# Other PSUM banks for the y transposes of a fused MetaFormer block, and other waits in front of two groups of transposes

## What was changed

The y transposes write banks 0 and 1 and no longer banks 2 and 3, and `gate_y` reads them there. They no longer wait for the readers of banks 2 and 3 (`m3_free`); inside the loop they wait for ScalarE's copy of the result out of the same bank (`res_free[k]`), and ahead of the loop for nothing but the gather. `weights_by_experts`, the next writer of bank 1, waits for the gating of the y (`y_gated`) in place of the result's copies, except in the last step, where there is no y; there it waits for the copies as before.

```diff
-            def y_by_channels(b, hf):
+            def y_by_channels(b, hf, result_before=False):
                 pe.wait_ge(gathered[hf].sem, gathered[hf].at(b + 1, 0))
                 for k in range(KC):
-                    pe.wait_ge(m3_free[k].sem, m3_free[k].at(2 * b + hf - 1, 2))
-                    transpose_tiles(bank[2 + k], lambda i: xtm[:, TPH * hf + i, k * P:(k + 1) * P]).then_inc(
+                    if result_before:
+                        pe.wait_ge(res_free[k].sem, res_free[k].at(2 * b + hf - 1, 0))
+                    transpose_tiles(bank[k], lambda i: xtm[:, TPH * hf + i, k * P:(k + 1) * P]).then_inc(
                         y_full[k].sem, 1)
...
-            def weights_by_experts(v, par):
+            def weights_by_experts(v, par, ahead):
                 pe.wait_ge(w3_ready.sem, w3_ready.at(v, 1))
                 pe.wait_ge(x3l_ready[1].sem, x3l_ready[1].at(v, 1))
-                for k in range(KC):
-                    pe.wait_ge(res_free[k].sem, res_free[k].at(v, 0))
+                if ahead:
+                    pe.wait_ge(y_gated.sem, y_gated.at(v + 1, KC))
+                else:
+                    pe.wait_ge(res_free[1].sem, res_free[1].at(v, 0))
+                    pe.wait_ge(res_free[0].sem, res_free[0].at(v, 0))
                 transpose_tiles(bank[1][0:3 * PART, :],
...
-                weights_by_experts(v, par)
+                weights_by_experts(v, par, ahead)
...
                 result_by_channels(v, par, ahead)
                 if y_ahead:
-                    y_by_channels(b + 1, hf)
+                    y_by_channels(b + 1, hf, True)
...
                     dve.wait_ge(y_full[k].sem, y_full[k].at(v, 1))
-                    dve.tensor_tensor(z[:, k, :], bank[2 + k][:, :], rg[:, KC + k, hf * HALF:(hf + 1) * HALF],
+                    dve.tensor_tensor(z[:, k, :], bank[k][:, :], rg[:, KC + k, hf * HALF:(hf + 1) * HALF],
                                       ALU.mult).then_inc(y_gated.sem, 1)
```

## What the kernel has to compute

```python
x = x + _L0_conv_ref(_ln_c(x), ...)      # block 1: mixer
t = _to_tokens(x)                        # tokens x channels
t = t + _L0_ffn_ref(_ln_t(t), ...)       # block 2: experts
return _from_tokens(t, x)

# mixer
xz = silu(einsum('oc,bchw->bohw', in_proj_w, x) + in_proj_b)
x_ssm, res, gate = split(xz, 3, axis=1)
xf = silu(depthwise_conv3(x_ssm))                  # over the tokens
...                                                # permute, selective scan, permute back -> y_h
y = y_h.reshape(Bsz, d_inner, H, W)
y = y * silu(gate) + res
return silu(einsum('oc,bchw->bohw', out_proj_w, y) + out_proj_b)

# experts, E = 8, every one of them computed for every token
gate_logits = softmax(x @ gate_w + gate_b)
weights = gate_logits * (gate_logits >= 0.1);  weights /= sum(weights)
for e in range(E):
    out = out + weights[:, e:e + 1] * (x @ expert_w[e] + expert_b[e])
```

## Where the time went without the edit

| what | us |
|---|---|
| median of 3 runs | 1038.72 (1037.44 to 1042.02) |
| time of the profiled execution | 1042.02 |
| its span in the profile | 1040.2 |
| PE busy over the span | 924.8 (89%) |
| PE busy in 665 to 730 us (two steps) | 64.67 of 65.00 |
| DVE busy in the same stretch | 52.15 |
| ACT busy in the same stretch | 22.28 |
| granted TensorE clock there | 1.00 of full speed |

### Profiler output for the unedited kernel

One profiled execution on the slowest core, in us unless ns is written; L12 is line 12 of the kernel. 1 busy time (PEld: TensorE's weight loads), 2 busy tenths in 40 slices (PEclk: granted clock), 3 DMA queues, 4 the chain that ended last, 5 costly groups with the idle time before them and its releaser, 6 DMA issues.

```text
span 1040.2 us, 15638 instructions
## 1 busy us (share of the span) xinstructions
PE 924.8 (89%) x4658; PEld 717.2 (69%) x4658; DVE 751.8 (72%) x2003; ACT 534.3 (51%) x1036; POOL 484.1 (47%) x549
## 2 busy tenths in 40 slices
PE   4998999998766877676679999999999999999997
PEld 3887888876444554444467778777787777877776
DVE  5678778552766777675558778787787877878875
ACT  2787777766787888775423333333333333333330
POOL 2166578757677777887371323413234232340000
PEclk8999999987687888887889999999999999999999
DMA  5235675476263434543340131401314013140001
GB/s 165 97 102 177 184 189 169 129 174 173 69 149 117 131 106 133 158 128 96 129 163 24 43 136 40 162 25 46 131 40 161 25 47 130 41 161 20 20 1 41
DMA packets 63689, 110.07 MB, mean 106 GB/s; under 512 B 18538, under 2 KB 44436, under 8 KB 60564
## 3 DMA queue, kind: packets, MB, share of 16 engines
q1 hardware_dynamic: 54388, 90.23, 27.3%
q0 software_dynamic: 7168, 18.03, 6.5%
q10 hardware_dynamic: 2080, 1.19, 0.7%
HBM read 61.51 MB, written 47.92 MB: 105 GB/s over the span
## 4 chain that ended last, share of the span: by engine, by line
PE 62%; POOL 16%; DVE 6%; DMA 5%; issue 5%; ACT 3%; SPq 1%; ACTq 0%; POOLq 0%; DVEq 0%
PE bank L1405 34%; POOL sm L713 10%; PE bank L1137 6%; PE bank L1341 5%; PE bank L1314 4%; PE bank L1369 2%; PE bank L1147 2%; PE bank L1265 2%; DMA score_scratch<-score 1%; PE bank L1353 1%; DMA bc_scratch<-r 1%; DVE kbd L1816 1%; PE bank L1197 1%; DMA xin<-rows_scratch,turn 1%; DMA bl<-bc_scratch 1%
## 5 line engine op out<-in xcount | busy, mean ns | idle before, releaser
L781 POOL TENSOR_TENSOR ssm<-ssm,rg 128x512 f32<-128x512 f32 x30 | 35.1, 1193 | 257.3 <-DVE ssm L1875 257.3
L769 POOL DMA_INDIRECT xtm<-y_scratch,idxu x112 | 111.0, 991 | 76.3 <-DVE idxu L1867 45.4
L1405 PE MATMUL bank<-wexph,xhl 128*128 128x512 f32 x512 | 144.1, 403 | 0.5 <-DVE xf L1981 0.5
L713 POOL TENSOR_TENSOR sm<-sm,rg 128x512 f32<-128x512 f32 x96 | 122.6, 1277 | 46.4 <-DVE rg L1801 34.5
L1405 PE MATMUL bank<-wexph,cr 128*128 128x512 f32 x512 | 143.2, 401 | 0.0
L1405 PEld LDWEIGHTS bank<-wexph,xhl 128*128 128x128 f32 x512 | 93.2, 188 | 23.1 <-DVE xf L1981 2.3
L1405 PEld LDWEIGHTS bank<-wexph,cr 128*128 128x128 f32 x512 | 93.4, 188 | 21.9 <-DVE ysb L1981 1.7
L1801 DVE TENSOR_TENSOR rg<-rg,bank 128x512 f32<-128x512 f32 x112 | 72.4, 680 | 28.6 <-PE bank L1265 18.0
L946 ACT ACTIVATE rg<-dists,aown 128x512 f32<-128x512 f32 x128 | 81.7, 720 | 0.0
L1405 PE MATMUL bank<-wexpl,xhl 128*128 128x512 f32 x256 | 80.7, 396 | 0.0
L1405 PE MATMUL bank<-wexpl,cr 128*128 128x512 f32 x256 | 80.4, 395 | 0.0
(11 more groups left out here) (308 smaller groups left out, 2094.7 us busy)
## 6 DMA issues: line engine op xcount, KB each, us to landing
xin<-in_x SPq DMA_DIRECT2D x16, 1024.0 KB, 5.3
res_gate_scratch<-rg SPq DMA_DIRECT2D x16, 1024.0 KB, 10.6
rg<-res_gate_scratch SPq DMA_DIRECT2D x8, 2048.0 KB
y_scratch<-ysb SPq DMA_DIRECT2D x16, 512.0 KB, 2.9
out<-stage SPq DMA_DIRECT2D x16, 512.0 KB, 2.8
rows_scratch<-stage SPq DMA_DIRECT2D x8, 580.0 KB, 7.0
bc_scratch<-r SPq DMA_DIRECT2D x16, 288.0 KB, 4.2
rows_scratch<-xr SPq DMA_DIRECT2D x6, 580.0 KB, 8.6
```

What stands on the lines that cost most here:

```text
L713: pool.tensor_tensor(total, bc(dskip[:, :], 1, ST) if s == 0 else total, new, ALU.add).then_inc(summed.sem, 1)
L769: pool.indirect_dma_start(out=xtm[:, t, h * P:(h + 1) * P], out_offset=None, in_=y_d[b // GB].rearrange("q p s c -> (q p s) c"), in_offset ...
L1405: last = pe.matmul(bank[4 + i][:, :], x_[:, k, i * P:(i + 1) * P], w[:, 2 * ep * KC + k:2 * ep * KC + k + KC + 1:KC, :], start=(n + k == 0 ...
```

## Expected

The prediction took TensorE to set the pace in the final stage, so a wait there lengthens each step: 14 steps of 0.55 us, 7.7 us on 1038.7, give 1046.4 us, between 1041.5 and 1049.5, with a 0.84 chance of slower.

## On the chip

Change in run time: +0.66%.

The changed kernel is slower: 1048.22 us median (1041.81 to 1049.66) against 1039.63 (1035.57 to 1045.76) for the kernel before in the same set, 13 runs each; the ratio is 1.0066 with a 95% interval of 1.0047 to 1.0086, which is +6.9 us (+4.9 to +8.9) on 1039.6. The two medians are 8.6 us apart; the ratio is not their quotient, and both differences lie in the interval. The span of the profiled execution went from 1040.2 to 1044.4 us.

What follows compares the result with a forecast made beforehand.

Steps and rivals of the forecast that it cites:

- what it removes is worth nothing: Final stage, y transposes: the old wait for VectorE's first softmax operation was met at 752.52 us, before the load at 754.50.
- the gating wait in front of the weights' transposes costs nothing: Softmax weights' transposes: the gating they newly wait for is over at 756.86 us, while TensorE comes to them at 758.0.
- The size of the raw wait: In front of the y transposes: waiting for ScalarE's result copies makes the y weight loads 0.63 to 0.66 us later.
- 8.4 us at most: Upper figure for the whole loop: 14 steps of the final stage at 0.6 us each.
- the hand-over back from ScalarE to TensorE: From the end of ScalarE's result copy to the y weight load: taken as 0.1 us, like the way there.
- nearly nothing is absorbed: Behind the y transposes: gating moves back 0.2 to 0.6 us and the output projection moves with it, so the delay stays.
- nothing later in the step shows slack on TensorE: Rest of the step: TensorE has no later idle time that could take up the delay.
- the strongest way to the other side: Weight loads hide most of the wait, gating and projection slip less; a step grows under 0.2 us, time about 1040.5.
- The sum: Whole loop: 14 steps at 0.55 us each, 7.7 us added to 1038.7, giving 1046.4 us.

## Review

### Why the prediction was right, and which of its terms were off

The forecast was slower, by 14 steps of 0.55 us or 7.7 us on the 1038.7 of the three runs at hand, to 1046.4 us. The changed kernel measured 1048.22 us, and the runs put the difference at +6.9 us, +0.66%. The direction and the mechanism were right; the cost of a step was put too high.

**The cause.** TensorE now waits, in front of the y transposes, for ScalarE to copy the result out of the two banks that it has just filled, and that wait is the whole cost of the change. With this wait alone added to the kernel before, and no bank changed, the kernel took 1045.8 us, 1.0056 (1.0033 to 1.0079) of the time before, and its step grew from 32.36 to 32.80 us; the changed kernel has 32.74. With all of the change kept, but one expert group (1.4 us in the chain) moved between the result transposes and the y transposes, the step was 32.36 again and the time 0.998 (0.9959 to 1.0) of before. The same move on the kernel before gave 1.0008 (0.9987 to 1.003), with the step at 32.36.

The wait itself is a bank's hand-over. The Trainium skill, "PSUM — Partial Sum Buffer", section "PSUM bank collisions raise a hardware error", says that the chip neither arbitrates nor stalls when two engines meet on one bank, and that semaphores should guard PSUM by bank in the simple version. So the y transposes into the result's banks need a wait like this one, and without it they would also overwrite a result that ScalarE has not copied yet; no run here let two engines meet on a bank.

**That what it removes is worth nothing** was right. The later of the two old waits, for VectorE's first softmax operation, had been met 2 us before the y weight load (752.52 against 754.50 us), and the y transposes followed the result transposes without a gap.

**That the gating wait in front of the weights' transposes costs nothing** was right: alone in the kernel before it left the step at 32.36 us.

**The size of the raw wait** was sized close. It was worked out as 0.63 to 0.66 us and taken as 0.55 for safety. (The "8.4 us at most" that the forecast gave for 14 steps used 0.6 and not these; they make 8.8 to 9.2.) The chain shows 0.58 (2.33 us for what took 1.75), the first y weight load starts 0.57 later. What the estimate had too high was the hand-over back from ScalarE to TensorE: it took 0.1 us from the way there, and in the changed kernel the chain has 0.04 between the copy's end and the y transposes. The Trainium skill, "TensorE: Matmul & The Clock Gate", section "Step-by-step: what each phase is for", says that weight loads can be pulled ahead of matmuls in flight. Before the change the trace agrees: the first y load starts at 754.50, while the result transposes run until 754.76, and its matmul at 754.60. Now they start together, at 755.96 and 755.97. Pulling the load ahead does not hide the wait, since the load waits too: it has 0.55 us of idle time in front of it, put down to ScalarE's copy.

**That nearly nothing is absorbed**, and that nothing later in the step shows slack on TensorE, was the step that was wrong. Of the 0.58 us 0.26 come back at the output projection, which takes 2.84 us in place of 3.07 and has no 0.03 in front of it. That leaves 0.32, and the step grows by 0.38. The other 0.06 are for the most part in the expert group behind the y transposes: in every other step it takes 2.89 to 2.93 us in the changed kernel and 2.79 to 2.81 in the rest and before; why is open. These are the chain's lines for the projection, before the change:

```profile
761.66 0.48 PE bank L1394 x4
762.13 0.03 issue
762.16 3.07 PE bank L1341 x12
```

and the lines of the two timelines for VectorE's low part of z (the gated y, which the projection takes in a high and a low part, and whose low part it waits for), and for the projection's first weight loads, before and then after the change:

```profile
760.74 1.29 DVE L1881 TENSOR_TENSOR xhl<-ssm,xhl 128x512 fp32r<-128x512 f32 x2
762.16 0.77 PEld L1341 LDWEIGHTS bank<-xhl,wouth 128*128 128x128 f32 x4 [0.23 <-issue]
```

```profile
761.97 1.29 DVE L1885 TENSOR_TENSOR xhl<-ssm,xhl 128x512 fp32r<-128x512 f32 x2
763.39 0.76 PEld L1342 LDWEIGHTS bank<-xhl,wouth 128*128 128x128 f32 x4
```

The prediction read the 0.03 of "issue" as all the time that TensorE waited for VectorE's low part of z. But before the change the weight load for the projection stood idle for 0.23 us, and the projection then took 3.07 us where it takes 2.84 when it is not kept waiting: here a late load shows in the length of the group behind it and only to 0.03 as a gap in front of it. In the changed kernel TensorE comes to the projection 0.60 us later, VectorE's low part only 0.34 later (it starts at 760.74 before and at 761.97 after, less the 0.89 by which the changed kernel is later at this place of its profile), so 0.26 of the old wait disappear, and nothing is left of it. The low part slips less because the gating that feeds it starts only 0.20 later, the low end of the 0.2 to 0.6 that the forecast had allowed. Before the change the gating began 0.35 us behind VectorE's last softmax operation, at 755.57, though the fourth y transpose had ended at about 755.20 (estimated as 754.60 + 3 x 0.11 + 0.27); so the y had 0.37 us to spare there, and of its delay of 0.57 only 0.20 reach VectorE. The other 0.14 come in behind the gating, where a pair of VectorE's sums over the expert results takes 1.00 us in place of 0.87. With the wait hidden by the moved expert group, the idle time of the projection's load is back: 3.3 us over 12 steps, and 3.0 over 11 with the same move on the kernel before, against 2.8 over 12 before and none in the changed kernel. That gating and projection slip less than TensorE is what the forecast had named as the strongest way to the other side; it happened in part, and took 0.2 us of a step and not all of it.

**The sum** was 14 x 0.55 = 7.7 us. The traces give 13 x 0.38 = 4.9 for the steps after the first wait, and step 0 with its first wait 0.6, not yet paid back when its interval ends: 5.5 us, at the low end of what the runs measured, +4.9 to +8.9 us. (The last of the 14 waits is not paid back: the output projection behind it takes 2.80 us in both kernels.) The profile has 6.1 in the final stage, and the last 0.6 is the output projection of the first step, 4.64 us before and 5.25 after. That is the clock and not the wait: TensorE stood idle for 6.00 us in front of it in both kernels, and the granted clock over the projection was 0.62 before and 0.54 after, so that time multiplied by clock is 2.88 and 2.84. In the kernel with the wait alone it took 4.56 at 0.63, with the final stage at 518.27, 6.3 over before, and in the changed kernel with the expert group moved 4.57. The raw wait was taken 0.03 too low and the absorption of 0.2 left out, so the forecast of 7.7 us is 2.2 above what the steps give; that it lies inside the interval of the runs is in part the width of that interval. Between the 5.5 us of the steps and the central 6.9 us of the runs 1.4 us stay unassigned; they lie inside the interval.

### What to carry to other kernels

- A PSUM bank saved by writing into one that has just been filled can put the reader's whole copy on the writer's path, here 0.6 us of ScalarE and two hand-overs, once a step, though ScalarE was busy only a third of the time. With independent matmuls as long as the copy between the two groups (one expert group of 1.4 us was enough here) the bank was reused at no cost.
- When an engine is delayed, look in the rows of the engines that feed it for how far each slips: a delay is given back at the next place where it already waited for one that slips less. On TensorE look for such places in the idle time of the weight loads and in groups that take longer than their like, as the chain puts only a part of them down as "issue".
- Where a time scatters by about 1% from run to run (1035.57 to 1045.76 us for the kernel before), the period of a repeated line in one profile resolves hundredths of a microsecond; here it told 32.36 from 32.74, and four kernels whose wait was hidden or absent had 32.36 each.

### What the runs showed of the hardware that was not expected

- The hand-over from ScalarE's copy to TensorE's y transposes took 0.04 us in the chain, less than the 0.1 us from the transposes to the copy. With two waits before each group, the old and the new, it was 0.04 and 0.14 in turn from step to step.
- In step 0 the output projection follows 6.00 us in which TensorE is idle, at a granted clock of 0.50 from 531 us on, which is 1.2 GHz. In the kernel before the clock was 0.50 from 534 to 536 us, 0.62 from 536 to 538, a stretch in which it rose from the lower level to the upper, and 1.00 from 538 on; twelve matmuls that take 2.84 us in later steps when they are not kept waiting took 4.64. In the changed kernel the same twelve took 5.25, and in the other four kernels 4.56 to 4.74, one of which has every bank and wait of the change (4.57). So 0.5 to 0.7 us lie between profiles for which no wait of the change accounts; why the clock rose later in that one profile is open.

These are the windows of those twelve matmuls in the kernel before, the changed kernel and the kernel with the added wait alone, in this order (columns as below; the 13 of PE count one matmul at the border):

```profile
534.02:538.66 4.64, 4.64 (x13) 3.72 (x14) 3.54 (x7) 1.13 (x2) 3.54 (x4) 0.62 0.86 357
532.04:537.29 5.25, 5.25 (x13) 4.19 (x14) 3.53 (x7) 1.13 (x2) 4.16 (x4) 0.54 0.89 370
531.96:536.52 4.56, 4.56 (x13) 3.67 (x14) 3.54 (x7) 1.13 (x2) 3.47 (x4) 0.63 0.86 355
```

The windows of the kernel before (stretch, us, busy time of PE, PEld, DVE, ACT, POOL, granted clock, DMA share, GB/s):

```profile
531.00:534.00 3.00, 0.00 (x0) 0.00 (x0) 1.68 (x3) 2.08 (x3) 2.74 (x3) 0.50 0.43 89
534.00:536.00 2.00, 1.98 (x5) 1.60 (x6) 1.91 (x5) 0.46 (x1) 1.50 (x2) 0.50 0.66 262
536.00:538.00 2.00, 2.00 (x7) 1.59 (x6) 1.18 (x3) 0.69 (x1) 1.39 (x3) 0.62 1.01 428
538.00:540.00 2.00, 2.00 (x10) 1.60 (x9) 1.04 (x2) 0.69 (x1) 1.70 (x2) 1.00 0.86 359
```

TensorE is busy all the time from 534 us on, but in the two stretches at the lower clock it gets through 5 and 7 matmuls and at 1.00 through 10.
